# An audio tower on one core: the norms' products, the gathered rows' scaling and the last sums shared out anew between GpSimd and VectorE, chunk by chunk, and every engine's order drawn up anew

## The chip, the cores and the metric

The kernel runs on one core of one Trainium2 chip. Its time is in device microseconds of that core, and the time that counts is the median of several runs. The core has TensorE (PE, matmuls), VectorE (DVE), ScalarE (ACT), GpSimd (POOL) and SyncE (SP, which issues the plain DMAs). Each runs its own instructions in order, and semaphores tie them together.

## The reference

The input is x of 128 sequences, 125 frames and 128 channels. Five stages follow one another, and after all but the first the result is added to what went in; each of them begins with a layer norm.

```python
windows = user_batch[:, idx, :]                       # 8 taps over the frames
out = jax.nn.relu(jnp.einsum('blfd,fd,fdk->blk', windows, filt, W) + b_k)
...
# attention 0: a scan along the tokens
A_bar = jnp.exp(-jax.nn.softplus(delta)); u = (1.0 - A_bar) * Bm * x_proj
_, h = lax.associative_scan(_scan_combine, (A_bar, u), axis=1)
return (C * h) @ Wy + by
...
# feed-forward 0: 8 binary gates per token choose the signs of a 64 x 64 matrix
gate = bin_gate(jax.nn.sigmoid(einsum('hbi,ei->hbe', xh, proj_w) + proj_b))
w = jnp.einsum('hbe,heio->hbio', gate, weight)
y = jnp.einsum('hbi,hbio->hbo', jnp.sign(xh), jnp.sign(w)) * scale
...
# attention 1: causal, with phases: cos and sin of tanh projections, cumulated over the tokens
# feed-forward 1: gelu(x @ W1), a router that takes the best of 8 experts, its matrix Wd[e], its probability
```

## The kernel before

**Chunks.** The 128 sequences are 16 chunks of 8 sequences with 117 tokens each. A chunk goes through a FRONT (convolution, norm 1, scan attention, norm 2, gates) and a BACK (second residual sum, norm 3, phase attention, norm 4, experts). Between them lies a sort. The 8 gates make 256 patterns, and every token has to be multiplied with the sign matrix of its pattern. So the tokens' signs are scattered to DRAM, sorted by pattern (GpSimd, indirect DMAs), read back in strips, multiplied with their matrices, stored, and gathered again (GpSimd). This goes by two groups of 8 chunks. Group 0's strips are 0 to 11, group 1's are 12 to 23. A strip cannot be loaded before the last scatter of its group, and the first gather of a group waits for its last strip's store.

**Jobs.** All work is cut into jobs, each named by its engine and a word, and numbered here behind a dot: `POOL norm3.4` is GpSimd's `norm3` for chunk 4. The ones that matter:

- `norm1` to `norm4` on GpSimd raise the sums of squares to the power -0.5 (tiles `rstd_a`, `rstd_b`; L1523). Before them stand the centred values on VectorE (`xc`, L1140; the job is `norm1`, the tail of `y`, `h3` or `attend`), the squares on ScalarE, and their sum on VectorE (`squared`, tile `ss`, L1149). After them, `xn1` to `xn4` multiply the centred values with rstd (L626, the same line on either engine), and `turn1` to `turn4` transpose that on TensorE (L706) and copy it in two parts (ScalarE, then VectorE, tile `xt_lo`).
- `scatter0`, `scatter1` (L1545) and `gather0`, `gather1` (L1554): four indirect DMAs each, so eight of each kind per chunk.
- `ysum` (L1559): the gathered rows times `scale`. `h3` on VectorE (L1407) adds the kept residual, centres it, and needs `attend` of two chunks earlier.
- `h5` (L1569): the last sum of a chunk, before its store.
- On TensorE: `conv`, `x`, `b`, `delta`, `c`, `y` of the front; `table` (the matrices), `slots`, `turn_strip` (L846) and `block_y` (L856) of the sort; `enc`, `value`, `phase`, `score`, `attend`, `up0`, `up1`, `logits_t`, `logits`, `down0` to `down3` (L922), `turn_gate` and `bias` of the back. VectorE picks the expert out of each `down` by twelve predicated copies per chunk (L1316).

**What sets the order.** The order is neither written out nor left to a compiler. `planned()` simulates the five engines at build time: each job has a duration, a due time (fourth number of its row in the tables FRONT, BACK, SORT, ...) and jobs to wait for. Whenever an engine is free it takes, of what is ready, the job with the earliest due time. The lists that come out are each engine's program. The results of TensorE's jobs go to four PSUM slots, which the same plan hands out.

`ELSEWHERE` moves a job of a range of chunks to another engine; in the kernel before:

```python
ELSEWHERE = {
    "POOL hid_lo0": ("DVE hid_lo0", 1.17, 762.6, range(0, 16)),
    "POOL hid_lo1": ("DVE hid_lo1", 1.39, -384.7, range(0, 16)),
    "POOL xn1": ("DVE xn1", 0.69, -299.9, range(0, 16)),
    "POOL xn2": ("DVE xn2", 0.69, 335.6, range(0, 16)),
}
```

Of the kernel before, what the change touches and what calls it, by code (L numbers as in the profile page):

```python
# [63 lines left out]
    ("SP load_x", 0.1, 3.0, 14.6, "", "ACT frames_hi 2, POOL frames_lo 2"),  # L64
    ("ACT frames_hi", 1.04, 0, 1071.1, "SP load_x", "PE conv 2"),
    ("POOL frames_lo", 2.41, 0, 186.6, "ACT frames_hi", ""),
    ("PE conv", 6.76, 0, 323.5, "POOL frames_lo", ""),
    ("ACT odd", 1.04, 0, 58.5, "PE conv", "DVE conv 1"),
    ("DVE conv", 1.35, 0, -621.5, "ACT odd", "PE turn 1"),
    ("PE turn", 0.7, 0, -45.8, "DVE conv", ""),  # L70
    ("ACT turn", 0.58, 0, -414.3, "PE turn", "DVE y 2"),
    ("DVE norm1", 1.59, 0, 216.0, "ACT turn", "POOL xn1 1"),
# [104 lines left out]
    ("ACT block_gates", 0.5, 0, -172.6, "PE block_gates", ""),  # L177
# [1516 lines left out]
```

## Time and profile before

| what | value |
|---|---|
| time, median of 3 runs | 920.32 us (915.29 to 921.23) |
| the profiled execution's own time | 918.41 us |
| its span, first to last instruction | 916.6 us |
| mean granted TensorE clock | 0.831 |
| busy: TensorE, VectorE, ScalarE, GpSimd | 774.3, 631.9, 468.7, 500.6 us |

The profile is of one execution. Busy time says how long an engine computed; waiting, and the issuing of DMAs, is not in it. The table of stretches gives busy time between two points in time; a wait's releaser is what ended the idle time before an instruction. The granted clock is the share of TensorE's full 2.4 GHz; it has two levels here, full and half.

### The profile page before, as it was taken

The numbers are of one execution on the slowest core, as the hardware profiler recorded it, in microseconds if no ns is written. First come the engines' busy times: TensorE is split into PE (matmuls) and PEld (weight loads), VectorE is DVE, ScalarE is ACT, GpSimd is POOL, SyncE is SP. The second block draws the span as 40 slices with busy tenths as digits, with TensorE's granted clock in tenths as the row PEclk, the third lists the DMA queues.
The fourth block names the chain that finished last, engine by engine and source line by source line (L and its number), as shares of the span: only waits on it lengthen the run. The fifth ranks groups of instructions, "written<-read, shape, count | busy, mean of one in ns | idle before, by whom it ended". The sixth has DMA issues, their size and how long they took to land.

```text
span 916.6 us, 15785 instructions
## 1 busy us (share of the span) xinstructions
PE 774.3 (84%) x5708; PEld 594.0 (65%) x5708; DVE 631.9 (69%) x1255; ACT 468.7 (51%) x645; POOL 500.6 (55%) x417
## 2 busy tenths in 40 slices
PE   4868789989798598838759797799999999999985
PEld 3746667767577476626647575677777777777653
DVE  5658787888567552346455854547999999998854
ACT  2434365565543337624744543766565666665420
POOL 5513143233688850288788878858676767232110
PEclk9967797998577568555658988798999999999987
...
DMA packets 29293, 46.85 MB, mean 51 GB/s; under 512 B 7832, under 2 KB 11800, under 8 KB 28936
## 3 DMA queue, kind: packets, MB, share of 16 engines
q1 hardware_dynamic: 21024, 41.95, 15.1%
...
q8 instruction: 47, 0.77, 0.3%
...
## 4 chain that ended last, share of the span: by engine, by line
PE 35%; POOL 20%; issue 12%; ACT 4%; DMA 3%; SPq 2%; DVE 1%; POOLq 0%; ACTq 0%; DVEq 0%
PE slot L922 17%; POOL xs_sorted L1545 11%; POOL yg L1554 4%; PE slot L717 3%; PE slot L905 3%; PE slot L893 2%; POOL rstd_a L1523 2%; ACT frames_or_hid L1090 2%; PE slot L870 1%; PE slot L911 1%; DMA staged<-xs_sorted 1%; SPq L685 1%; PE slot L878 1%; DMA y_sorted<-staged 1%; PE slot L935 1%
## 5 line engine op out<-in xcount | busy, mean ns | idle before, releaser
L1554 POOL DMA_INDIRECT yg<-y_sorted,place x128 | 135.5, 1058 | 54.6 <-issue 41.4
L1545 POOL DMA_INDIRECT xs_sorted<-xs,place x128 | 135.0, 1054 | 39.1 <-issue 37.7
L1316 DVE COPY_PREDICATED slot<-expert_bit,slot 117x512 f32<-117x512 int32 (+2 forms) x192 | 90.4, 471 | 24.9 <-PE slot L922 20.1
L922 PE MATMUL slot<-w_hi,frames_or_hid_hi 128*117 128x512 f32 x256 | 105.3, 411 | 0.0
L922 PE MATMUL slot<-w_lo,frames_or_hid_hi 128*117 128x512 f32 x256 | 102.1, 399 | 0.0
L922 PE MATMUL slot<-w_hi,frames_or_hid_lo 128*117 128x512 f32 x256 | 101.9, 398 | 0.0
L1523 POOL TENSOR_TENSOR rstd_b<-ss_b,power 117x8 f32<-117x8 f32 x32 | 53.4, 1669 | 83.1 <-DVE ss_b L1149 82.9
L1523 POOL TENSOR_TENSOR rstd_a<-ss_a,power 117x8 f32<-117x8 f32 x32 | 55.0, 1718 | 53.3 <-DVE ss_a L1149 53.2
L1528 POOL TENSOR_TENSOR frames_or_hid_lo<-frames_or_hid,frames_or_hid_hi 128x1000 fp32r<-128x1000 f32 x16 | 37.7, 2356 | 68.1 <-ACT frames_or_hid_hi L977 64.6
L1569 POOL TENSOR_TENSOR h<-h_bias,picked 117x512 f32<-117x512 f32 x16 | 24.7, 1543 | 90.7 <-DVE h_bias L1444 90.6
L1090 ACT ACTIVATE frames_or_hid<-slot,kept 128x936 f32<-128x936 f32 x32 | 33.2, 1037 | 64.4 <-PE slot L717 64.4
L729 PE MATMUL slot<-frames_or_hid_hi,taps_hi 128*128 128x472 f32 x128 | 51.6, 403 | 13.7 <-POOL frames_or_hid_lo L1528 13.3
L717 PE MATMUL slot<-xt_hi_a,w_hi 64*128 64x468 f32 x160 | 47.0, 581 | 10.9 <-DVE xt_lo_a L1153 8.9
L922 PEld LDWEIGHTS slot<-w_hi,frames_or_hid_lo 128*117 128x117 f32 x256 | 46.6, 182 | 14.2
L922 PEld LDWEIGHTS slot<-w_hi,frames_or_hid_hi 128*117 128x117 f32 x256 | 46.9, 183 | 13.1 <-issue 0.7
L922 PEld LDWEIGHTS slot<-w_lo,frames_or_hid_hi 128*117 128x117 f32 x256 | 46.7, 183 | 12.2
L729 PE MATMUL slot<-frames_or_hid_lo,taps_hi 128*128 128x472 f32 x128 | 49.8, 389 | 0.0
L729 PE MATMUL slot<-frames_or_hid_hi,taps_lo 128*128 128x472 f32 x128 | 49.6, 388 | 0.0
L1399 DVE TENSOR_TENSOR frames_or_hid_lo<-frames_or_hid,frames_or_hid_hi 128x936 fp32r<-128x936 f32 x32 | 42.3, 1322 | 10.4 <-ACT frames_or_hid_hi L1097 9.8
L706 PE MATMUL slot<-kept,xn_b 117*128 117x117 f32 x128 | 22.4, 306 | 26.0 <-POOL xn_b L626 13.1
L982 ACT ACTIVATE odd_or_qphase<-slot,kept 64x936 f32<-64x936 f32 x16 | 16.6, 1038 | 50.6 <-PE slot L729 50.6
L717 PE MATMUL slot<-xt_hi_a,w_lo 64*128 64x468 f32 x160 | 38.8, 477 | 0.0
...
## 6 DMA issues: line engine op xcount, KB each, us to landing
...
xs_sorted<-xs,place POOLq DMA_INDIRECT x128
```

The lines of the kernel that those rows point to most:

```text
L717: mm = pe.matmul(ps(job, c)[:, h, 0:COLS], w(name)[rows(h), k * P:k * P + P], norm[n][part][rows(h), :], start=(i == 0), stop=(i == 2))
L729: mm = pe.matmul(conv_ps(c)[:, h, :, :], tap[:, f:f + 2, :].rearrange("p f k -> p (f k)"), frame[:, c % 2, h::2, f:f + LEN + 1], start=(n ...
L905: mm = pe.matmul(ps("logits_t", c)[0:CH, 0, 0:COLS], route_w[:, k, h, :], tokens[:, k, h, :], start=(n == 0), stop=(n == 7))
L922: mm = pe.matmul(ps(name, c)[0:LEN, i, :], tokens[:, k, s % 2, cols(s // 2)], w("w_down")[:, down], start=(n == 0), stop=(n == 5))
L1090: act.activation(hid[:, k, :, :], halves(ps(name, c)), ACT.Gelu, bias=par("b_up")[:, k:k + 1]).then_inc(drains(name, c), 1)
L1316: dve.copy_predicated(pairs[:, :, :, 0, :], mask, pairs[:, :, :, 1 << k, :]).then_inc(select_dve, 1)
L1399: dve.tensor_tensor(hid_lo[:, k, :, :], hid[:, k, :, :], hid_hi[:, k, :, :].bitcast(F32), ALU.subtract).then_inc(hid_lo_ready, 1)
L1523: pool.tensor_tensor(tok(norm[n]["rstd"]), tok(norm[n]["ss"]), tok(power), ALU.pow).then_inc(rstd_ready[n], 1)
L1528: pool.tensor_tensor(frames_lo[:, c % 2, :, :], frames[:, c % 2, :, :], frames_hi[:, c % 2, :, :].bitcast(F32), ALU.subtract).then_inc(fra ...
L1545: pool.indirect_dma_start(xs_dram[g % 2], bass.IndirectOffsetOnAxis(place[0:LEN, q:q + 1], 0), xs[0:LEN, c * SEQS + 2 * p + h, :], None).t ...
L1554: pool.indirect_dma_start(yg[c % 2][0:LEN, 2 * p + half_, :], None, y_dram[g], bass.IndirectOffsetOnAxis(place[0:LEN, q:q + 1], 0)).then_i ...
L1569: pool.tensor_tensor(tok(h5[c % 2]), tok(h4_bias), tok(picked), ALU.add).then_inc(h5_ready, 1)
```

## The change

The code of the jobs stays as it is. Changed are the numbers from which the order is planned, and which engine does four kinds of job:

- `xn1`, `xn2`: of chunks 0 to 7 now on GpSimd, of 8 to 15 on VectorE as before.
- `xn3`, `xn4`, `ysum`, `h5`: of chunks 0 to 5 now on VectorE, of 6 to 15 on GpSimd as before.
- All due times, many durations of the plan by a few hundredths, and the spacing of chunks, so that all five queues are arranged anew.

```diff
-    ("POOL norm2", 1.78, 0, 117.2, "DVE squared2", "POOL xn2 1"),
+    ("POOL norm2", 1.71, 0, 636.5, "DVE squared2", "POOL xn2 1"),
...
-FRONT_EACH, BACK_FROM, BACK_EACH = 66.69, 1291.8, 49.83
+FRONT_EACH, BACK_FROM, BACK_EACH = 82.98, 1679.5, 140.42
 
 SORT_DUE = (
-    (518.6, (-601.7, 36.59), (752.1, 52.04), (-295.2, 42.29)),
-    (1052.1, (-155.3, 13.77), (1503.6, 18.51), (485.6, 8.98)),
+    (632.4, (-1020.5, 46.24), (635.5, 84.31), (-211.1, 63.12)),
+    (1296.3, (217.8, 3.64), (1509.5, 12.86), (926.3, 23.58)),
 )
 
 ELSEWHERE = {
-    "POOL hid_lo0": ("DVE hid_lo0", 1.17, 762.6, range(0, 16)),
-    "POOL hid_lo1": ("DVE hid_lo1", 1.39, -384.7, range(0, 16)),
-    "POOL xn1": ("DVE xn1", 0.69, -299.9, range(0, 16)),
-    "POOL xn2": ("DVE xn2", 0.69, 335.6, range(0, 16)),
+    "POOL hid_lo0": ("DVE hid_lo0", 1.17, 954.9, range(0, 16)),
+    "POOL hid_lo1": ("DVE hid_lo1", 1.39, 848.3, range(0, 16)),
+    "POOL h5": ("DVE h5", 0.74, 322.2, range(0, 6)),
+    "POOL ysum": ("DVE ysum", 0.79, -785.4, range(0, 6)),
+    "POOL xn1": ("DVE xn1", 0.69, -823.0, range(8, 16)),
+    "POOL xn2": ("DVE xn2", 0.69, 350.8, range(8, 16)),
+    "POOL xn3": ("DVE xn3", 0.69, 246.1, range(0, 6)),
+    "POOL xn4": ("DVE xn4", 0.69, -969.8, range(0, 6)),
 }
```

In the changed file lines after the tables have numbers higher by 4: L1558 there is L1554 here.

**GpSimd, from the first gather on** (an x4 is one half of a chunk). Before:

```order
L1554 DMA yg<-y_sorted,place 117x64 x16
L1559 TENSOR_TENSOR ysum<-yg,kept 117x512
L1523 TENSOR_TENSOR rstd_b<-ss_b,power 117x8
L1554 DMA yg<-y_sorted,place 117x64 x4
L1559 TENSOR_TENSOR ysum<-yg,kept 117x512
L1523 TENSOR_TENSOR rstd_a<-ss_a,power 117x8
L626 TENSOR_TENSOR xn_a<-xc_a,rstd_a 117x512
L1554 DMA yg<-y_sorted,place 117x64 x4
L1523 TENSOR_TENSOR rstd_a<-ss_a,power 117x8
L626 TENSOR_TENSOR xn_a<-xc_a,rstd_a 117x512
L1559 TENSOR_TENSOR ysum<-yg,kept 117x512
L1554 DMA yg<-y_sorted,place 117x64 x12
```

And in the changed kernel, from the same gather:

```order
L1558 DMA yg<-y_sorted,place 117x64 x16
L1527 TENSOR_TENSOR rstd_b<-ss_b,power 117x8
L1558 DMA yg<-y_sorted,place 117x64 x4
L1527 TENSOR_TENSOR rstd_a<-ss_a,power 117x8
L1558 DMA yg<-y_sorted,place 117x64 x8
L1527 TENSOR_TENSOR rstd_a<-ss_a,power 117x8
L1558 DMA yg<-y_sorted,place 117x64 x8
L1549 DMA xs_sorted<-xs,place 24576x64 x20
L1527 TENSOR_TENSOR rstd_b<-ss_b,power 117x8
L1527 TENSOR_TENSOR rstd_a<-ss_a,power 117x8
L1549 DMA xs_sorted<-xs,place 24576x64 x8
L1558 DMA yg<-y_sorted,place 117x64 x4
```

The products of `ysum` and `xn` are gone from it; DMAs and norms follow one another in nearly the order of before.

**VectorE, around the scan of chunk 2** (L1352 is the scan, L1357 the product `c.2`). Before:

```order
L1153 TENSOR_TENSOR xt_lo_b<-slot,xt_hi_b 128x468
L626 TENSOR_TENSOR xn_b<-xc_b,rstd_b 117x512
L1347 SCALAR_TENSOR_TENSOR drive_or_ang<-th_or_enc,drive_or_ang 128x936
L1352 SCALAR_TENSOR_TENSOR state_or_score<-decay_or_phase,drive_or_ang 128x936
L1165 TENSOR_TENSOR zed_hi<-slot,kept 117x64
L1167 TENSOR_TENSOR zed_gate<-slot,zed_hi 117x64
L1169 SCALAR_TENSOR_TENSOR bits<-zed_gate,kept 117x64
L1171 TENSOR_REDUCE digits<-bits 117x16
L1173 TENSOR_TENSOR onehots<-smalls,digits 117x256
L626 TENSOR_TENSOR xn_a<-xc_a,rstd_a 117x512
L1357 SCALAR_TENSOR_TENSOR state_or_score<-slot,kept,state_or_score 128x936
```

In the changed kernel:

```order
L1157 TENSOR_TENSOR xt_lo_b<-slot,xt_hi_b 128x468
L1351 SCALAR_TENSOR_TENSOR drive_or_ang<-th_or_enc,drive_or_ang 128x936
L1356 SCALAR_TENSOR_TENSOR state_or_score<-decay_or_phase,drive_or_ang 128x936
L1169 TENSOR_TENSOR zed_hi<-slot,kept 117x64
L1171 TENSOR_TENSOR zed_gate<-slot,zed_hi 117x64
L1173 SCALAR_TENSOR_TENSOR bits<-zed_gate,kept 117x64
L1175 TENSOR_REDUCE digits<-bits 117x16
L1177 TENSOR_TENSOR onehots<-smalls,digits 117x256
L1361 SCALAR_TENSOR_TENSOR state_or_score<-slot,kept,state_or_score 128x936
```

`xn2.1` (tile `xn_b`) and `xn1.3` (tile `xn_a`) have left VectorE's queue here.

**TensorE, where the strips of group 1 begin.** Before, behind down0.2 and down1.2:

```order
L922 MATMUL slot<-w_lo,frames_or_hid_hi 117x512
L922 MATMUL slot<-w_hi,frames_or_hid_lo 117x512
L706 MATMUL slot<-kept,xn_b 128x117 x4
L846 MATMUL slot<-smalls,staged 128x128 x16
L922 MATMUL slot<-w_hi,frames_or_hid_hi 117x512
```

In the changed kernel, behind attend.3:

```order
L939 MATMUL slot<-kept,gate_t 117x256 x2
L897 MATMUL slot<-val,state_or_score 117x65 x8
L850 MATMUL slot<-smalls,staged 128x128 x16
L909 MATMUL slot<-frames_or_hid_hi,route_w 64x468 x2
L909 MATMUL slot<-frames_or_hid_lo,route_w 64x468 x2
L909 MATMUL slot<-frames_or_hid_hi,route_w 64x468 x2
L909 MATMUL slot<-frames_or_hid_lo,route_w 64x468 x2
L860 MATMUL slot<-table_room,strip_xt 64x64 x64
L850 MATMUL slot<-smalls,staged 128x128 x16
L915 MATMUL slot<-kept,odd_or_qphase 117x16 x4
L860 MATMUL slot<-table_room,strip_xt 64x64 x64
L850 MATMUL slot<-smalls,staged 128x128 x16
```

The first strips stood behind down0.2, down1.2 and turn4.3 (and behind enc.4, value.4, logits_t.2, phase.4 and logits.2 ahead of those); now all of these come behind the first strips, value.4 behind the last. down2.2, down3.2, score.4, bias.2, attend.4, up1.3, enc.5, logits_t.3, phase.5 and logits.3, which stood among the strips, now come behind the last one. Around group 0's last scatter GpSimd's norm2.12 and frames_lo.15 stand behind scatter1.7 instead of ahead of it, and in every back chunk TensorE's value comes behind up0 instead of ahead of logits_t, and turn3 behind turn_gate instead of ahead of it in chunks where it stood so.

## Rows read from the trace of the kernel before

**Rows 1.** The page, part 1: busy us, share of the span, instructions.
```profile
PE 774.3 (84%) x5708; PEld 594.0 (65%) x5708; DVE 631.9 (69%) x1255; ACT 468.7 (51%) x645; POOL 500.6 (55%) x417
```
**Rows 2.** Busy time by stretch: its limits, length, engines, PEclk, DMA share, GB/s.
```profile
233.86:335.27 101.41, 81.42 (x616) 65.70 (x616) 61.96 (x133) 44.17 (x68) 82.62 (x71) 0.63 0.08 20
...
383.30:554.95 171.65, 129.26 (x860) 98.22 (x858) 97.68 (x231) 82.08 (x114) 140.33 (x128) 0.70 0.10 24
554.95:605.18 50.23, 40.97 (x592) 31.75 (x592) 19.85 (x39) 32.59 (x38) 40.32 (x37) 0.80 0.54 141
605.18:860.00 254.82, 250.14 (x1567) 186.01 (x1568) 230.08 (x481) 155.49 (x208) 145.77 (x120) 0.99 0.09 23
```
**Rows 3.** GpSimd's groups, 383.30 to 554.95: busy us, mean ns, idle before.
```profile
L1545 POOL DMA_INDIRECT xs_sorted<-xs,place x64 | 65.0, 1016 | 19.1 <-issue 19.1
L1554 POOL DMA_INDIRECT yg<-y_sorted,place x40 | 43.8, 1096 | 21.8 <-issue 11.3 <-DMA y_sorted<-staged 10.4 <-POOL ysum L1559 0.2
...
L1559 POOL TENSOR_TENSOR ysum<-yg,kept 117x512 f32<-117x512 bf16 x5 | 5.8, 1164 | 0.1
L626 POOL TENSOR_TENSOR xn_a<-xc_a,rstd_a 117x512 f32<-117x512 f32 x5 | 5.2, 1044 | 0.4
L626 POOL TENSOR_TENSOR xn_b<-xc_b,rstd_b 117x512 f32<-117x512 f32 x3 | 3.2, 1077 | 0.2
L1569 POOL TENSOR_TENSOR h<-h_bias,picked 117x512 f32<-117x512 f32 x2 | 2.6, 1303 | 0.1
```
**Rows 4.** GpSimd in order of time: start, us, what, idle before it.
```profile
335.30 1.68 POOL L1523 TENSOR_TENSOR rstd_b<-ss_b,power 117x8 f32<-117x8 f32 x1
...
383.30 1.08 POOL L1554 DMA_INDIRECT yg<-y_sorted,place  x1 [10.37 <-DMA y_sorted<-staged]
```
**Rows 5.** TensorE in order of time: group 1's first and last strip.
```profile
559.62 1.01 PE L846 MATMUL slot<-smalls,staged 128*128 128x128 bf16 x8 [0.68 <-DMA staged<-xs_sorted]
...
604.13 1.05 PE L856 MATMUL slot<-table_room,strip_xt 64*64 64x64 bf16 x32 [0.36 <-issue]
```
**Rows 6.** Busy time by stretch: the start, and one later front chunk.
```profile
43.00:108.12 65.12, 45.44 (x251) 34.41 (x250) 45.05 (x69) 26.54 (x36) 13.78 (x8) 0.71 0.40 138
177.07:193.39 16.32, 15.06 (x125) 11.81 (x123) 14.29 (x23) 9.76 (x16) 6.02 (x4) 1.00 0.17 48
```
**Rows 7.** VectorE in order of time, ahead of y.2.
```profile
94.22 0.68 DVE L626 TENSOR_TENSOR xn_a<-xc_a,rstd_a 117x512 f32<-117x512 f32 x1
```
**Rows 8.** VectorE's groups over the whole span.
```profile
L1316 DVE COPY_PREDICATED slot<-expert_bit,slot 117x512 f32<-117x512 int32 (+2 forms) x192 | 90.4, 471 | 24.9 <-PE slot L922 20.1
...
L1140 DVE SCALAR_TENSOR_TENSOR xc_a<-h_or_h,sum_a 117x512 f32<-117x512 f32 x32 | 27.0, 844 | 2.0 <-POOL xn_a L626 1.0
...
L626 DVE TENSOR_TENSOR xn_b<-xc_b,rstd_b 117x512 f32<-117x512 f32 x16 | 11.1, 691 | 6.1 <-PE slot L706 2.8 <-issue 1.7 <-POOL rstd_b L1523 1.5
```
**Rows 9.** GpSimd and VectorE in order of time, at 28 us.
```profile
28.46 2.33 POOL L1528 TENSOR_TENSOR frames_or_hid_lo<-frames_or_hid,frames_or_hid_hi 128x1000 fp32r<-128x1000 f32 x1 [3.50 <-ACT frames_or_hid_hi L977]
...
28.79 2.56 DVE L1140 SCALAR_TENSOR_TENSOR xc_a<-h_or_h,sum_a 117x512 f32<-117x512 f32 x1
```
**Rows 10.** Busy time by stretch, parts of one steady back chunk.
```profile
680.99:686.99 6.00, 6.00 (x29) 4.67 (x29) 5.69 (x18) 4.38 (x7) 5.65 (x5) 1.00 0.00 1
686.99:704.77 17.78, 17.23 (x125) 12.59 (x123) 16.88 (x30) 9.93 (x14) 9.92 (x10) 1.00 0.14 35
692.70:693.44 0.74, 0.74 (x7) 0.66 (x8) 0.68 (x2) 0.00 (x0) 0.45 (x1) 1.00 0.05 8
698.85:701.11 2.26, 2.26 (x22) 1.91 (x21) 2.26 (x3) 1.04 (x1) 0.62 (x1) 1.00 0.28 92
701.11:704.77 3.66, 3.66 (x27) 2.05 (x26) 3.56 (x6) 2.28 (x4) 1.16 (x1) 1.00 0.22 73
```
**Rows 11.** Busy time by stretch: group 0's twelve strips.
```profile
343.02:377.94 34.92, 27.39 (x537) 22.96 (x536) 8.72 (x13) 26.83 (x31) 3.28 (x2) 0.77 0.61 159
```
**Rows 12.** TensorE's waits, 681.06 to 799.90: us in total, times, longest.
```profile
PE slot L935 <- ACT gate_t L1112: 2.0, 5, 0.5
```

More of the change, by code:

```diff
@@ L63 @@
 FRONT = (
[L64 to L72, printed above, removed]
[10 rows of a table removed]
@@ new lines @@
+    ("PE turn", 0.7, 0, -141.5, "DVE conv", ""),
+    ("ACT turn", 0.58, 0, -271.5, "PE turn", "DVE y 2"),
+    ("DVE norm1", 1.59, 0, -213.8, "ACT turn", "POOL xn1 1"),
[10 rows of a table added]
+    ("ACT delta", 2.15, 0, 369.3, "PE delta", "DVE scan 1"),
+    ("PE b", 1.09, 0, -353.1, "DVE turn1", ""),
+    ("DVE b", 1.2, 0, 979.1, "PE b, ACT x", ""),
+    ("DVE scan", 3.51, 0, 313.0, "DVE b, ACT delta", "PE y 1"),
[12 rows of a table added]
+    ("ACT signs", 0.64, 0, -361.1, "POOL xn2", ""),
+    ("PE gates", 1.32, 0, -935.2, "DVE turn2", ""),
@@ L113 @@
-    ("POOL ysum", 1.21, 0, -641.5, "POOL gather0, POOL gather1", "DVE h3 1"),
[9 rows of a table removed]
-    ("ACT enc", 1.04, 0, 313.0, "PE enc", "PE phase 1"),
-    ("PE phase", 1.33, 0, -776.7, "ACT enc", ""),
-    ("ACT phase", 1.2, 0, 845.4, "PE phase", "ACT sin 1"),
-    ("PE value", 1.42, 0, -105.8, "DVE turn3", ""),
-    ("ACT value", 0.6, 0, -457.3, "PE value", "PE attend 1"),
-    ("DVE fold", 1.28, 0, 647.4, "ACT phase", ""),
-    ("ACT sin", 2.45, 0, -114.7, "DVE fold", "PE score 1"),
-    ("PE score", 1.29, 0, 360.1, "ACT sin", ""),
@@ L131 @@
-    ("DVE score", 1.14, 0, 206.6, "PE score", "PE attend 1"),
-    ("PE attend", 2.32, 0, -99.2, "DVE score, ACT value", ""),
-    ("DVE attend", 1.99, 0, -438.3, "PE attend", "DVE bias 2, POOL xn4 1"),
-    ("ACT squares4", 0.64, 0, 610.4, "DVE attend", "DVE squared4 1"),
[13 rows of a table removed]
-    ("ACT logits_t", 0.66, 0, -194.3, "PE logits_t", "PE logits 1"),
-    ("PE logits", 1.27, 0, -488.9, "ACT logits_t", ""),
-    ("DVE logits", 1.94, 0, -425.1, "PE logits", "DVE down3 1"),
-    ("ACT zth", 0.27, 0, 343.8, "DVE logits", ""),
@@ new lines @@
+    ("POOL gather1", 5.26, 2.0, -110.2, "POOL gather0", ""),
+    ("POOL ysum", 1.21, 0, -156.5, "POOL gather0, POOL gather1", "DVE h3 1"),
[9 rows of a table added]
+    ("ACT enc", 1.04, 0, 1115.4, "PE enc", "PE phase 1"),
+    ("PE phase", 1.36, 0, -422.3, "ACT enc", ""),
+    ("ACT phase", 1.2, 0, 1013.1, "PE phase", "ACT sin 1"),
+    ("PE value", 1.92, 0, 183.3, "DVE turn3", ""),
+    ("ACT value", 0.6, 0, -487.4, "PE value", "PE attend 1"),
+    ("DVE fold", 1.28, 0, 857.3, "ACT phase", ""),
+    ("ACT sin", 2.45, 0, -32.0, "DVE fold", "PE score 1"),
@@ new lines @@
+    ("PE score", 1.31, 0, 208.6, "ACT sin", ""),
+    ("DVE score", 1.14, 0, 716.3, "PE score", "PE attend 1"),
+    ("PE attend", 2.4, 0, -396.6, "DVE score, ACT value", ""),
+    ("DVE attend", 1.69, 0, -45.0, "PE attend", "DVE bias 2, POOL xn4 1"),
+    ("ACT squares4", 0.64, 0, 1086.4, "DVE attend", "DVE squared4 1"),
[13 rows of a table added]
+    ("ACT logits_t", 0.66, 0, -158.4, "PE logits_t", "PE logits 1"),
+    ("PE logits", 1.32, 0, -962.1, "ACT logits_t", ""),
+    ("DVE logits", 2.04, 0, 154.5, "PE logits", "DVE down3 1"),
@@ L167 @@
+    ("ACT zth", 0.27, 0, 196.1, "DVE logits", ""),
+    ("DVE prob", 2.09, 0, 1578.5, "ACT zth", "PE turn_gate 1"),
[8 rows of a table added]
+    ("PE turn_gate", 0.41, 0, 664.4, "DVE prob", ""),
+    ("ACT turn_gate", 0.27, 0, 432.5, "PE turn_gate", "PE bias 1"),
+    ("PE bias", 0.95, 0, -893.3, "ACT turn_gate", ""),
+    ("DVE bias", 0.69, 0, 840.8, "PE bias", "POOL h5 1"),
+    ("POOL h5", 1.51, 0, -294.7, "DVE bias, DVE down3", "SP store_out 2"),
+    ("SP store_out", 0.1, 3.0, 111.9, "POOL h5", ""),
 )
 SORT = (
-    ("DVE sums", 0.72, 0, 1828.0, "", ""),
@@ L170 @@
[L170 to L177 removed]
+    ("DVE sums", 0.72, 0, 1182.9, "", ""),
+    ("PE totals", 0.73, 0, -76.8, "DVE sums", ""),
```

76 lines of the change are left out of this document (34 added, 42 removed), and 102 rows, old and new, of tables (BACK, FRONT).

## The prediction

> **What bounds the kernel now.** I began with busy time per engine [rows 1]: TensorE works 84% of the span, so only its idle time and its slow clock can be won. The table of stretches [rows 2] says where they lie. From 605 to 860 us TensorE is busy 250.1 of 254.8 us: bound by TensorE. Before that it idles, 42 us in the stretch 383 to 555 alone, at a mean granted clock of 0.70 against 0.99 later. In just that stretch GpSimd is busy 140.3 of 171.7 us, and its groups [rows 3] say with what: 64 scatters (group 1's, 8 chunks), 40 gathers and some products; the "issue" gaps stand in front of each indirect DMA. Its first gather waited 10.4 us for group 0's strips [rows 4], and from there to the last scatter (ends 554.95) it never stands: **GpSimd sets this stretch**. The handovers: last scatter to first strip turned by TensorE (559.62), last strip's products (604.13), then only back work of TensorE to the end [rows 5]. Likewise from 233.9 to 335.3 [rows 2], GpSimd scatters group 0. So the end is: GpSimd's queue up to the last scatter, then strips, then all TensorE work that the order has left behind them.
>
> **The start (xn1, xn2 of chunks 0 to 7 go to GpSimd).** From 43 to 108 us TensorE is busy only 45.4 of 65.1 us, then 15.1 of 16.3 per chunk [rows 6]: latency first, throughput afterwards. In the first part VectorE's queue is in the chain: `xn1.3` (0.68 us) [rows 7] runs directly ahead of the product `c.2` on which TensorE's y.2 waits, and `xn2.1` stands a little ahead of it. Taking two of them out brings y forward by some 1.3 us a round, in two rounds, plus about 1 us around `xn1.0` and `xn1.1`: 3 to 4 us. Against it: on GpSimd they take 1.04 to 1.08 us [rows 3] rather than 0.69 [rows 8]. And the two engines disturb each other: a centring product of VectorE took 2.56 us where it met a frames_lo of GpSimd that ran until 30.79 [rows 9]. I take **-3 us**, between -5 and +1. Eight further chunks of this change nothing while TensorE sets the pace: VectorE has 14.3 of 16.3 us filled, would shed 1.4 and at worst be blocked for 2.2 more, which is 15.1.
>
> The Trainium skill (SBUF — State Buffer, "SBUF: two separate sides") says that GpSimd and a two-input VectorE operation hold one shared port pair exclusively, the loser blocking for the whole instruction. The two rows of 28 us agree: 0.84 us of work (that group's mean [rows 8]) became 2.56. By that rule each moved xn may cost VectorE its whole 1.1 us in the latency-bound rounds, and this term would come out at about +1 instead of -3.
>
> **First scatters.** The new order puts one norm2 and frames_lo.15 behind the last scatter of group 0: 1.7 us [rows 4] and 2.3 us [rows 9], so it ends 4 us sooner relative to its start. But conv.15 stands ahead of the first strip on TensorE in both orders, needs that frames_lo, and the first strip was turned at 343.02, the moment conv.15 ended. TensorE loses only turn2.12, gates.12 and code.12 in front of it and waits longer for norm1.14, which now sits two half-scatters later. I take **-1 us** of the 4 (0 to -4).
>
> **The long GpSimd stretch.** Between the first gather and the last scatter the same 40 + 64 DMAs and 9 norms stay. Out go 5 ysum (5.8 us), 5 xn3 (5.2), 3 xn4 (3.2) and 2 h5 (2.6): 16.8 us [rows 3]. VectorE takes them at about 0.7 us each [rows 8], 10 us more on an engine that is busy 97.7 of 171.7 [rows 2]: covered, unless its queue order makes GpSimd wait. The tightest place is norm3.3, behind gather1.4: it needs attend.1, h3.3 and now also fold.2 ahead of squared3.3 on VectorE; walking these jobs with their durations both sides arrive within 1 us. I charge 1 us. **-16 us** (-17 to -8).
>
> So the first strip of group 1 is ready 20 us sooner, at 539.6 instead of 559.6. TensorE gets there in time because the new order puts the strips straight behind attend.3, which ended at 538.9 in this trace, and moves eight jobs (four of chunk 2, three of chunk 4, turn4.3) behind their start.
>
> **Inside and behind the strips.** A back chunk of the steady part shows prices [rows 10]: 6.0 us for down0, down1 and turn4; 17.8 for all the rest, and in this rest 3.7 for logits_t, phase and logits, 2.3 for enc and value, 0.7 for up0. The strip stretch of before, 45.6 us from 559.6 to 605.2 [rows 5], carries the rest except value. The new one carries the 6.0, the 3.7, up0 and enc. Value counted once on either side, the difference is 17.8 - 6.0 - 3.7 - 2.3 - 0.7 = 5.1. I shorten the stretch by it, **-5 us**, to 40.5; group 0's twelve strips took 34.9 [rows 11] with less other work between them, so 38 is my floor. turn4.3 now needs norm4.3, which comes behind three gathers; it may cost 1 to 2 us (-7 to -3).
>
> Behind the last strip there is now more TensorE work: down2.2, down3.2, value.4, score.4, up1.3 and so on to logits.3. That is the 17.8 us less up0 (0.7) and turn3 (about 0.5, an estimate), which are done by then: **+16.5 us** (+16 to +19, the upper end for a lower clock).
>
> **The steady part.** Chunks 3 to 5 put xn4, h5 on VectorE, five jobs of 0.7 us in three chunks. VectorE is busy 22.6 of 23.8 us per chunk (5.7 + 16.9 [rows 10]), so about +1 us. In return turn3 now stands between turn_gate and bias on TensorE, where it stood waiting 0.2 or 0.5 us for ScalarE's gate_t, 2.0 us in five chunks [rows 12]: up to -4 over ten chunks, but VectorE allows hardly half. Together **-1 us** (-4 to +2).
>
> **The sum**: -3 - 1 - 16 - 5 + 16.5 - 1 = -9.5 us. The profiled execution took 918.41 us with a span of 916.6, so 908.9; the median of the three runs stands 1.9 us above that execution, and half of that I allow for: **909.5 us**.
>
> **Rivals.**
> 1. *The released GpSimd time returns as a wait* (no change): GpSimd stands for VectorE at norm3 and norm4, so that 7 of the 16 us come in only as waits, and the front gives nothing (+3). -9.5 + 7 + 3 = +0.5: 919.5 us, and 915 to 923 around it. For it: the forecast is a difference of large terms, 26 minus 16.5. Against: VectorE has 74 us of idle time there.
> 2. *More is won*: the whole 4 us of the first scatters, -5 in front, the strips at their floor and the gate waits gone: about -18, 901 us. For it: the mean granted clock was 0.63 and 0.70 where TensorE idled and 0.99 where it did not [rows 2], and work packed more tightly could get more of the high level.
> 3. *Slower*: VectorE's selects block GpSimd. ysum, xn and h5 sit in VectorE's queue among the selects of a chunk, twelve copies of 0.47 us [rows 8], 5.6 us; if norm3.3, norm3.4, norm4.2 and norm4.3 each wait for one such round, 22.6 us come in: -9.5 + 22.6 = +13, 932 us. It makes the kernel slower from 9.5 us of such waits on. Against: before, GpSimd waited for VectorE nowhere in this stretch [rows 3].
> 4. *The orders differ too little to matter*: DMA and issue jitter swallow it, within 1%. The three runs spread over 5.9 us.
> 5. *By the shared port* (the rule above): the front term turns to +1, 4 us above the -3: 913.5 us, a gain under 1%.
>
> **How the numbers follow.** A measurement of this kernel can hardly tell less than about 1%, 9.2 us, from no change: faster is under 911.1, slower over 929.5. Forecast 0.50 (its own range 903 to 916, about 0.36 of it under 911.1), rival 2 0.14, rival 5 0.10, rivals 1 and 4 together 0.17, rival 3 0.09. Faster: 0.36 + 0.14 = 0.50; slower 0.09; the rest, 0.41. For 8 in 10 the range reaches from rival 2 to past rival 1: 901 to 924.
>
> **What would show it.** Right: GpSimd from first gather to last scatter in 154 to 158 us without waits for VectorE; the last scatter ends near 535; the last strip's products near 580; conv.8 some 3 us sooner; a steady period of 23.4 to 23.8 us, and slightly over 24 for chunks 3 to 5. Wrong: rstd rows of GpSimd waiting for ss rows over 2 us between 380 and 535, first strips no sooner than 555, or TensorE idle behind the last strip, waiting for gelu or selects, since up0.3 and value.4 then come behind the strips on ScalarE.

## The result, and the profile after

The change makes the kernel slower, by half a percent. Over 20 runs each on the same chips the changed kernel took 921.12 us in the median (917.9 to 932.91), the kernel before 916.18 (913.35 to 922.02): ratio 1.0048, interval 1.0029 to 1.0066. The three runs shown ahead of the prediction (median 920.32) lay high. Forecast were 909.5 us, a gain of 1.2% on those three. The profiled execution of the changed kernel took 920.89 us, span 919.1, granted clock 0.842. Ratios below are to the kernel before, run on the same chip; they and their intervals leave out executions in a slower state, here the one of 932.91 us and below one each in value_ahead, xn12_vector and thin_products (there 1319.99 us), while the medians include them.

The page's first part, busy us and share of the span, which answers to [rows 1]:

```profile
PE 766.0 (83%) x5708; PEld 583.8 (64%) x5708; DVE 640.6 (70%) x1263; ACT 473.9 (52%) x646; POOL 501.1 (55%) x409
```

The stretches, limits set by the same events as in [rows 2]: group 0's scatters, first gather to last scatter of group 1, strips of group 1, what is behind them, steady part (limits, length, busy PE, PEld, DVE, ACT, POOL, clock, DMA share, GB/s):

```profile
233.33:331.49 98.16, 72.30 (x576) 57.37 (x576) 56.41 (x121) 40.90 (x63) 79.21 (x69) 0.67 0.07 18
384.27:543.04 158.77, 117.17 (x801) 88.03 (x802) 93.98 (x223) 74.10 (x107) 127.78 (x113) 0.67 0.10 24
547.74:588.40 40.66, 35.20 (x545) 27.90 (x545) 13.26 (x33) 25.69 (x31) 26.11 (x24) 0.75 0.59 153
588.40:606.84 18.44, 16.85 (x116) 12.18 (x116) 13.33 (x21) 14.22 (x17) 10.22 (x9) 1.00 0.25 56
606.84:860.00 253.16, 246.63 (x1541) 180.58 (x1541) 229.18 (x493) 158.39 (x209) 132.29 (x112) 1.00 0.08 21
```

GpSimd's stretch did shrink, from 171.7 to 158.8 us, the strips from 45.6 to 40.7, and 18.4 us of work came behind them. So far the forecast's picture holds. Six terms, each from the two profiled executions, against their forecast:

| step | forecast | measured |
|---|---|---|
| start, to the first scatter | -3 | -0.5 (233.86 to 233.33) |
| from there to the first gather | -1 | +1.5 (383.30 to 384.27 in all) |
| first gather to last scatter | -16 | -12.9 |
| strips of group 1 | -5 | -4.9 |
| TensorE's work behind the last strip | +16.5 | +18.5 |
| from down0.3 to the end | -1 | +0.8 |
| sum | -9.5 | +2.5 |

GpSimd's groups in that stretch, as in [rows 3] (busy us, mean ns, idle before):

```profile
L1549 POOL DMA_INDIRECT xs_sorted<-xs,place x64 | 67.2, 1050 | 19.2 <-issue 19.2
L1558 POOL DMA_INDIRECT yg<-y_sorted,place x40 | 45.7, 1142 | 21.2 <-issue 11.6 <-DMA y_sorted<-staged 9.6
L1527 POOL TENSOR_TENSOR rstd_a<-ss_a,power 117x8 f32<-117x8 f32 x5 | 8.3, 1667 | 0.1
L1527 POOL TENSOR_TENSOR rstd_b<-ss_b,power 117x8 f32<-117x8 f32 x4 | 6.6, 1654 | 0.0
```

All products are gone and no norm waits for VectorE, but the 104 indirect DMAs take 112.9 us instead of 108.8. Single executions differ by less than the 4 us: in the six traces with the new order and all its products (in two of them two norms have moved), the sum is 111.6 to 113.3 us. Here is one of these DMAs in order of time over all engines (start, us). VectorE's `xn4.1` begins when GpSimd's norm releases it, and GpSimd's next scatter issues 0.2 us later; it takes 1.43 us where a free one takes 0.98.

```profile
490.88 0.69 DVE L630 TENSOR_TENSOR xn_b<-xc_b,rstd_b 117x512 f32<-117x512 f32 x1 [0.31 <-POOL rstd_b L1527]
...
491.07 1.43 POOL L1549 DMA_INDIRECT xs_sorted<-xs,place  x1 [0.22 <-issue]
```

It is not the moved products alone. Of the 104 DMAs, 15 took 1.25 us or more, and each of them began while VectorE ran an instruction that reads two tiles, none of them `slot` (PSUM): six beside a moved product, three beside the sum of h3 that follows `ysum`, six beside work that VectorE did before too. The first gather is one of these last: it began inside the scan and ended 0.9 us behind it, as the scatter above ended 0.9 us behind its product:

```profile
384.08 2.11 DVE L1356 TENSOR_TENSOR_SCAN state_or_score<-decay_or_phase,drive_or_ang 128x936 f32<-128x936 f32 x1
...
384.27 2.81 POOL L1558 DMA_INDIRECT yg<-y_sorted,place  x1 [9.58 <-DMA y_sorted<-staged]
```

TensorE's waits from 455 to 560 us (us in total, times, longest):

```profile
PE slot L710 <- DVE xn_b L630: 15.1, 2, 7.7
PE slot L909 <- DVE frames_or_hid_lo L1403: 4.2, 2, 3.6
PE slot L850 <- DMA staged<-xs_sorted: 2.8, 2, 2.4
```

The two waits on `xn_b` are turn4.0 and turn4.2. Behind turn4.2's stands this, from VectorE's, GpSimd's and TensorE's order of time:

```profile
515.72 0.68 DVE L1153 TENSOR_REDUCE ss_b<-sq_b 117x8 f32<-117x520 f32 x1
...
527.35 0.98 POOL L1549 DMA_INDIRECT xs_sorted<-xs,place  x1 [0.30 <-issue]
528.36 1.67 POOL L1527 TENSOR_TENSOR rstd_a<-ss_a,power 117x8 f32<-117x8 f32 x1
530.02 1.63 POOL L1527 TENSOR_TENSOR rstd_b<-ss_b,power 117x8 f32<-117x8 f32 x1
...
532.51 0.43 PE L710 MATMUL slot<-kept,xn_b 117*128 117x117 f32 x1 [7.74 <-DVE xn_b L630]
```

norm4.2's input was ready at 516.4, yet the norm ran at 530.0, because the new order puts it behind scatter0.15, with two half-scatters of the group left where the old order had five. GpSimd never waits, so nothing of this shows on its side; it shows as 7.7 us of idle TensorE. attend.3 ended at 545.3, not at 538.9.

Last, the steady part. TensorE's waits from down0.6 to down0.12, first in the kernel before, then in the changed one:

```profile
PE slot L935 <- ACT gate_t L1112: 2.2, 6, 0.5
PE slot L928 <- DVE picked L1320: 0.3, 2, 0.2
```

```profile
PE slot L909 <- DVE frames_or_hid_lo L1403: 4.6, 6, 0.8
```

The gate waits went, as forecast, and a new one came in each of these chunks: logits_t now waits 0.76 us for hid_lo1. And the same span of six chunks, before and after:

```profile
680.99:823.61 142.62, 139.92 (x896) 103.69 (x895) 135.45 (x277) 89.56 (x122) 83.41 (x68) 1.00 0.08 21
```

```profile
678.87:824.70 145.83, 141.28 (x895) 103.12 (x894) 132.09 (x278) 91.20 (x121) 79.15 (x67) 1.00 0.08 22
```

That is 24.31 us a chunk against 23.77, or 3.2 us in six chunks, and behind them the changed kernel loses another 1.4. The table shows only +0.8 for this part because the kernel before takes 3.7 us more in another place: from down0.3 to down0.4 it needs 28.4 us, after 24.7. In part that is work and not loss, since its list has value.5 and value.6 there and the changed one value.5 alone (its value.4 stood ahead of down0.3, in the 18.4 us). The other part goes with the clock, 0.88 against 1.00 in these two rows:

```profile
605.11:633.47 28.36, 27.82 (x167) 20.87 (x163) 19.38 (x41) 15.72 (x22) 18.90 (x18) 0.88 0.14 26
```

```profile
606.84:631.54 24.70, 23.83 (x151) 17.16 (x150) 23.41 (x50) 15.15 (x20) 14.24 (x13) 1.00 0.11 27
```

### The profile page after: what moved, and what is told of

Same layout as the page of the kernel before. It is cut to its first block and busy times, and to the rows that moved or that the text cites. A ratio compares the mean times of both kernels' runs of the same rounds, so it can differ in the third digit from the quotient of the medians.

```text
span 919.1 us, 15786 instructions
## 1 busy us (share of the span) xinstructions
PE 766.0 (83%) x5708; PEld 583.8 (64%) x5708; DVE 640.6 (70%) x1263; ACT 473.9 (52%) x646; POOL 501.1 (55%) x409
## 5 line engine op out<-in xcount | busy, mean ns | idle before, releaser
L1558 POOL DMA_INDIRECT yg<-y_sorted,place x128 | 138.9, 1085 | 61.4 <-issue 50.7
L1549 POOL DMA_INDIRECT xs_sorted<-xs,place x128 | 138.1, 1079 | 43.9 <-issue 38.1
L733 PE MATMUL slot<-frames_or_hid_hi,taps_hi 128*128 128x472 f32 x128 | 53.6, 418 | 13.8 <-POOL frames_or_hid_lo L1532 13.1
L1573 POOL TENSOR_TENSOR h<-h_bias,picked 117x512 f32<-117x512 f32 x10 | 12.9, 1295 | 92.8 <-DVE h_bias L1448 92.8
L721 PE MATMUL slot<-xt_hi_a,w_hi 64*128 64x468 f32 x160 | 44.1, 543 | 11.2 <-DVE xt_lo_a L1157 9.0
L733 PE MATMUL slot<-frames_or_hid_hi,taps_lo 128*128 128x472 f32 x128 | 51.1, 399 | 0.0
L733 PEld LDWEIGHTS slot<-frames_or_hid_hi,taps_hi 128*128 128x128 f32 x128 | 26.2, 205 | 21.9 <-issue 14.9
```

Of the source, the lines that this page charges most:

```text
L721: mm = pe.matmul(ps(job, c)[:, h, 0:COLS], w(name)[rows(h), k * P:k * P + P], norm[n][part][rows(h), :], start=(i == 0), stop=(i == 2))
L733: mm = pe.matmul(conv_ps(c)[:, h, :, :], tap[:, f:f + 2, :].rearrange("p f k -> p (f k)"), frame[:, c % 2, h::2, f:f + LEN + 1], start=(n ...
L1549: pool.indirect_dma_start(xs_dram[g % 2], bass.IndirectOffsetOnAxis(place[0:LEN, q:q + 1], 0), xs[0:LEN, c * SEQS + 2 * p + h, :], None).t ...
L1558: pool.indirect_dma_start(yg[c % 2][0:LEN, 2 * p + half_, :], None, y_dram[g], bass.IndirectOffsetOnAxis(place[0:LEN, q:q + 1], 0)).then_i ...
```

## Experiments

Each but thin_products edits the planned lists and leaves all else. `put(queue, job, chunk, to, near)` takes a job out of one engine's list and puts it behind `near` in another's or the same one's (a last argument 0: ahead of it). Where TensorE's list changes, `slots_for(order)` deals the PSUM slots out anew by playing the fixed lists through with the plan's durations; on the two unedited orders it gives the slots that the kernels have.

**value ahead of logits_t again.**

```diff
+for c in range(5, CHUNKS):
+    put("PE", "value", c, "PE", ("enc", c))
+    put("ACT", "value", c, "ACT", ("enc", c))
+slot_of = slots_for(order)
```

> The changed kernel, but value of chunks 5 to 15 stands directly behind enc again on TensorE and ScalarE, ahead of logits_t, as in the kernel before. Theory A (the steady part lost its cover: in the changed kernel logits_t waits 0.8 us per chunk for hid_lo1, because value no longer stands between up1 and logits_t, while turn_gate ahead of turn3 saved only the gate_t waits): the period between two down0 falls from 24.30 to 23.4-23.8 us, the logits_t waits vanish, and the kernel ends 4 to 6 us sooner, at 915 to 917 us against 921. Theory B (the period is longer because VectorE or the norm order of GpSimd is late, the place of value is no matter): period stays at 24.2-24.3, time within 1.5 us of 921.

962.36 us, ratio 1.0501 (1.0462 to 1.0540). Both theories missed. The logits_t waits are gone, but the period is 27.8 us in most chunks and 29.4 in some, 28.2 in the mean (28.5 in the next text is a little high). One chunk in stretches, up to bias, the gap, and attend to logits, and the row of attend behind the gap:

```profile
694.58:709.63 15.05, 15.02 (x87) 11.32 (x86) 12.59 (x35) 8.55 (x12) 12.59 (x11) 1.00 0.06 9
709.63:711.63 2.00, 0.69 (x7) 0.31 (x5) 2.00 (x3) 1.97 (x3) 0.01 (x1) 1.00 0.06 8
711.63:722.39 10.76, 10.76 (x60) 7.86 (x60) 7.37 (x11) 4.10 (x8) 4.96 (x3) 0.68 0.14 45
```

```profile
711.63 0.39 PE L934 MATMUL slot<-val,state_or_score 117*117 117x65 f32 x2 [1.31 <-DVE state_or_score L1460]
```

TensorE stood 1.31 us for VectorE's score product, and after it the granted clock was 0.68 over 10.8 us, a mix of 1.2 and 2.4 GHz; ahead of it, it was 1.00. Against the 23.5 us that a chunk takes without this gap (next run), the gap accounts for 1.3 us and the clock for some 3. The product was late because the changed kernel has hid_lo0 ahead of score on VectorE, harmless only while value stands between up0 and score on TensorE.

**value and score, both.**

```diff
 for c in range(5, CHUNKS):
     put("PE", "value", c, "PE", ("enc", c))
     put("ACT", "value", c, "ACT", ("enc", c))
+    put("DVE", "score", c, "DVE", ("hid_lo0", c - 1), 0)
```

> The changed kernel with value directly behind enc (chunks 5 to 15) as in value_ahead, and score ahead of hid_lo0 on VectorE as in the kernel before. In value_ahead TensorE came to attend 1.3 us before VectorE's score product was there, and after that gap the granted clock stood at the lower level from attend to logits_t; the period was 28.5 us. Theory A (those two orders only work together: hid_lo0 ahead of score needs value between up0 and score): the gap is gone, the period is 23.4 to 23.8 us against 24.3 of the changed kernel, time 914 to 918 us. Rival (value at this place costs by itself, through a PSUM slot held longer): period stays at 26 us or more, time over 940.

915.14 us, ratio 0.9992 (0.9962 to 1.0023), 6 us under the changed kernel (5 by the ratios). Theory A holds; six chunks take 140.73 us, 23.46 each:

```profile
679.69:820.42 140.73, 140.04 (x895) 103.60 (x894) 132.02 (x276) 89.64 (x120) 79.65 (x67) 1.00 0.08 22
```

So the new places of value and score together are worth the whole slowdown. What else the new order changed in the steady part gains: 23.46 us against 23.77. That is turn_gate ahead of turn3 and, on GpSimd, norm3 ahead of xn4 and other places of gathers and h5; no run tells which of them does it. turn_gate alone doesn't:

```diff
+for c in range(3, CHUNKS - 3):
+    put("PE", "turn_gate", c, "PE", ("turn3", c + 3), 0)
+    put("ACT", "turn_gate", c, "ACT", ("turn3", c + 3), 0)
+slot_of = slots_for(order)
```

> The kernel before, with turn_gate ahead of turn3 on TensorE and ScalarE in chunks 3 to 12, nothing else. Forecast's theory: the gate_t waits of bias (2.2 us in six of them) go and the period falls from 23.77 by 0.2 to 0.4 us, 2 to 4 us in all, 913 to 915. Rival (VectorE or the chain through gelu and hid_lo1 sets the period, and turn_gate itself now waits for prob or for turn3's place): period 23.7 to 24.0, time within 1.5 us of 917.

916.18 us, ratio 0.9995 (0.9969 to 1.0021). In time the rival holds; the period is even longer, 24.1 us over six chunks. turn3 now waits, for a PSUM slot that a select of VectorE frees:

```profile
PE slot L743 <- DVE picked L1357: 4.4, 6, 0.8
```

**The start.** In the changed kernel, 16 products go back to VectorE at their places of before:

```diff
+for name, c, near in (("xn1", 0, ("squared1", 0)), ("xn1", 1, ("conv", 3)), ("xn2", 0, ("conv", 4)),
...
+    put("POOL", name, c, "DVE", near)
```

> The changed kernel, but xn1 and xn2 of chunks 0 to 7 are on VectorE again, at the places in its queue that they had before. Forecast's theory (taking them off VectorE brings the start forward): front is 3 us later, scatter0.0 starts at 236 to 237 instead of 233.3, time 922 to 925 us. Rival (on GpSimd they are dearer and block VectorE; the first rounds were slower for it): y.0 starts at 59-60 again instead of 62.2 and conv.8 at 141-142 instead of 145.5, but chunks 8 to 12 take 16.3 instead of 15.85 us each, so that scatter0.0 moves by under 1.5 us, time 919 to 922.

926.86 us (917.62 to 932.57), ratio 1.0104 (1.0046 to 1.0162). scatter0.0 starts at 237.2, as the forecast's theory said, but in the seven traces with the changed kernel's front unedited it starts anywhere between 231.2 and 239.3. The interval overlaps the changed kernel's. And the same move in the kernel before:

```diff
+for name, c, near in (("xn1", 0, ("norm1", 0)), ("xn1", 1, ("norm1", 1)), ("xn2", 0, ("norm2", 0)),
...
+    put("DVE", name, c, "POOL", near)
```

> The kernel before, with xn1 and xn2 of chunks 0 to 7 on GpSimd directly behind their norms, nothing else. Forecast's theory (off VectorE's chain the start comes forward): scatter0.0 starts 2 to 4 us before 233.9 and the kernel takes 912 to 915 us against 917. Port rival (a 1.05 to 2.7 us product on GpSimd in place of 0.69 us): no change or up to 4 us slower, 916 to 921. The granted clock of the front differs from run to run, so that the profile alone can mislead by some us and the interval of the runs decides.

916.75 us, ratio 0.9992 (0.9957 to 1.0028), scatter0.0 at 234.4. No gain is seen, and scatter0.0 starts no sooner; the interval alone would still allow 3 us. In the new order it stays open too.

**What lengthens the indirect DMAs.**

```diff
-eng.tensor_tensor(tok(norm[n]["xn"]), tok(norm[n]["xc"]), over_ch(norm[n]["rstd"]), ALU.mult)
+few = slice(0, 1 if n > 2 and c < 6 else SEQS)
+eng.tensor_tensor(tok(norm[n]["xn"])[:, few], tok(norm[n]["xc"])[:, few], over_ch(norm[n]["rstd"])[:, few], ALU.mult)
```

and the same for ysum of chunks 1 to 5: VectorE computes one of the eight sequences of these products and leaves out seven.

> The changed kernel, but VectorE's xn3, xn4 (chunks 0 to 5) and ysum (chunks 1 to 5) compute only one of eight sequences, so their products are incomplete and last 0.1 instead of 0.69 us. Theory A (each such product is released by GpSimd's norm or gather 0.2 us before GpSimd's next indirect DMA starts, and that DMA stands until the product is done, 1.43 us instead of 0.98, some 8 times): the indirect DMAs between first gather and last scatter lose 3 to 4 us (mean 1.085 to about 1.05 us), and the last scatter ends 3 to 4 us sooner, near 539.5 instead of 543.0. Rival (the DMAs are dearer for another reason, such as memory traffic or the scan and other long VectorE work): they lose under 1 us. The end moves by 0 to 3 us, since TensorE reaches the strips at 545.3.

918.40 us, ratio 1.0020 (0.9991 to 1.0049). From first gather to last scatter 154.95 instead of 158.77 us, and the groups:

```profile
L1556 POOL DMA_INDIRECT xs_sorted<-xs,place x64 | 65.9, 1030 | 19.2 <-issue 19.2
L1565 POOL DMA_INDIRECT yg<-y_sorted,place x40 | 43.1, 1078 | 22.5 <-issue 11.6 <-DMA y_sorted<-staged 10.9
```

109.0 us in the same 104 DMAs, where the changed kernel had 112.9 and no trace with its full products less than 111.6: as theory A has it. (The last scatter ends at 541.4, since this execution's first gather came 2 us later.) Twelve of the thinned products lie in this stretch. Of the 3.9 us, 0.6 are the first gather's, which met the scan later here; the rest is an estimated 0.3 us per product, out of the 1.1 that its move had taken off GpSimd.

The Trainium skill (SBUF — State Buffer, "SBUF: two separate sides") says that while VectorE runs an operation in a two-port performance mode, GpSimd is locked out of the shared port pair and can't write the descriptors of a DMA that it issues, so that the DMA looks blocked though nothing touches its data. The trace shows a delay of that kind beside plain products of two tiles, 1.43 us against 0.98 without; that the ports are the cause is not shown by these runs. The prediction used that section for VectorE against GpSimd's computing instructions and not for its DMAs.

**The products back on GpSimd**, in the changed order:

```diff
+for name, c, near in (("ysum", 0, ("gather1", 1)), ("ysum", 1, ("gather0", 2)), ("xn3", 0, ("norm3", 0)),
...
+    put("DVE", name, c, "POOL", near)
```

> The changed kernel, but ysum and xn3 of chunks 0 to 4, xn4 of chunks 0 to 2 and h5 of chunks 0 and 1 are on GpSimd again, where they stood before among gathers and scatters. Theory A (moving 16 us of them saved 12 to 13 us, the rest came back as longer indirect DMAs): first gather to last scatter takes 170 to 172 us instead of 158.8, first strip of group 1 turned near 560 instead of 547.7, and since TensorE now has its strips straight behind attend.3 it idles: the kernel takes 8 to 13 us more, 929 to 934 us. Rival (GpSimd does not set the stretch, the gain came from the order): last scatter moves by under 6 us, time under 926.

936.30 us, ratio 1.0227 (1.0194 to 1.0261), 15 us over the changed kernel and 2 over the range. First gather to last scatter 171.9 us, first strip 562.9. So GpSimd does set the stretch, and without the moved products the new order is 20 us worse than the old one. TensorE's longest wait is again turn4.2's, for norm4.2, which ran at 544.7 us:

```profile
547.60 1.01 PE L721 MATMUL slot<-kept,xn_b 117*128 117x117 f32 x4 [18.37 <-POOL xn_b L641]
```

**The products alone, in the old order**: the mirror of it in the kernel before.

```diff
+for name, c, near in (("ysum", 0, ("squared2", 15)), ("ysum", 1, ("xn2", 15)), ("xn3", 0, ("gates", 15)),
...
+    put("POOL", name, c, "DVE", near)
```

> The kernel before, with ysum and xn3 of chunks 0 to 4, xn4 of chunks 0 to 2, h5 of chunks 0 and 1 on VectorE, its order on TensorE untouched. First gather to last scatter falls from 171.7 to 158 to 160 us as in the changed kernel. Theory A (the strips then wait for TensorE, which has enc.4 to turn4.3 in front of them, 553.6 us in the trace of before, and nothing is left behind the last strip beyond what is there now): the first strip comes 4 to 7 us sooner and the kernel takes 910 to 914 us against 917. Rival (what GpSimd gives back turns into waits of the strips or a slower clock): within 2 us of 917.

906.73 us (903.31 to 910.67), ratio 0.9899 (0.9853 to 0.9945): 10 us under before and 14 under the changed kernel, more than theory A allowed. First gather to last scatter takes 159.85 us, as in the changed kernel, and TensorE's list is the old one. The three kernels from first gather to down0.3, before, after and this one:

```profile
383.30:605.10 221.80, 170.15 (x1451) 129.90 (x1449) 117.45 (x267) 114.67 (x152) 180.64 (x164) 0.72 0.20 50
```

```profile
384.30:606.80 222.50, 171.43 (x1478) 129.92 (x1477) 124.95 (x283) 115.90 (x155) 167.52 (x149) 0.72 0.21 52
```

```profile
382.60:594.50 211.90, 171.15 (x1452) 130.06 (x1451) 123.21 (x283) 114.66 (x152) 166.17 (x149) 0.71 0.21 53
```

TensorE works 170 to 171 us in all three. It idles 51.7, 51.1 and 40.8. The changed kernel gave GpSimd 13 us and gave TensorE almost none of them (0.6). With the same 15 products moved, the 104 DMAs take 109.4 us here and not 112.9, and GpSimd stands 4.8 us for VectorE (`ysum` and sums of squares) where it never stood for it in the changed kernel. So the 4 us of longer DMAs belong to the changed kernel's order, to what VectorE runs at each issue, and not to the move as such.

**The place of two norms.** First in this good kernel:

```diff
+put("POOL", "norm4", 2, "POOL", ("scatter0", 15))
+put("POOL", "norm3", 4, "POOL", ("norm4", 2))
```

> before_products with norm4.2 and norm3.4 behind scatter0.15, three scatters later, where the changed kernel has them. Theory A: turn4.2 waits some 12 us more, attend.3 ends 10 to 13 us later than 535.3, near 546 to 548, the first strip comes at 560 or later instead of 550.4 because eight jobs stand ahead of it, and most of the gain of before_products is gone: 914 to 918 us against 906.7. Rival (the place of the two norms is no matter): within 2 us of 906.7.

912.49 us, ratio 0.9958 (0.9928 to 0.9988), 6 us lost by moving two instructions of 1.65 us three half-scatters back. (This interval and that of before_products overlap at their ends; the traces, 9.0 us apart at down0.3, say the same.) The mechanism of theory A, a little smaller: 1.5 us less in the end, and the first strip 2 us sooner than expected. turn4.2:

```profile
531.27 0.43 PE L719 MATMUL slot<-kept,xn_b 117*128 117x117 f32 x1 [12.08 <-DVE xn_b L639]
```

attend.3 ended at 545.8 (10.5 us later), the first strip came at 557.7, down0.3 at 603.5 instead of 594.5. Then the reverse in the changed kernel, two half-scatters forward:

```diff
+put("POOL", "norm4", 2, "POOL", ("scatter1", 13))
+put("POOL", "norm3", 4, "POOL", ("norm4", 2))
```

> The changed kernel, but norm4.2 and norm3.4 stand behind scatter1.13 on GpSimd instead of behind scatter0.15 (two scatters earlier; in the trace of the changed kernel norm4.2's input ss_b was there at 516.4 us and norm4.2 began at 530.0, and TensorE's turn4.2 waited 7.7 us for it). TensorE's order is untouched. Theory A (late norms made TensorE idle ahead of the strips): turn4.2 starts at 521 to 523 instead of 532.5 and attend.3 ends 8 to 10 us sooner, near 536; the strips still come at 547.7, since GpSimd does the same work before its last scatter, and TensorE now idles right before them instead: down0.3 and the end move by under 1.5 us, about 921 us (without the value order). Rival (attend.3's place does set when strips are through): the end comes 4 us sooner or more.

920.78 us, ratio 1.0056 (1.0025 to 1.0087): no change in the median, as theory A says. (Its trace has down0.3 at 604.0, 2.8 us sooner than the changed kernel's, but comes from the fastest of twelve executions.) attend.3 ended at 532.8, and the idle time now stands in front of the strip:

```profile
547.43 0.37 PE L857 MATMUL slot<-smalls,staged 128*128 128x128 bf16 x2 [14.67 <-DMA staged<-xs_sorted]
```

And with work of chunk 2 put into that hole:

```diff
 put("POOL", "norm4", 2, "POOL", ("scatter1", 13))
 put("POOL", "norm3", 4, "POOL", ("norm4", 2))
+for eng, near, names in (("PE", ("attend", 3), ("down1", "down0", "logits", "logits_t")), ("ACT", ("up1", 2), ("zth", "logits_t")),
+                         ("DVE", ("logits", 2), ("down1", "down0", "prob"))):
+    for name in names:
+        put(eng, name, 2, eng, near)
+put("ACT", "squares4", 3, "ACT", ("up1", 2))
+slot_of = slots_for(order)
```

> As after_norm42_early, and besides logits_t.2, logits.2, down0.2 and down1.2 stand ahead of the first strip of group 1 on TensorE (with what belongs to them on ScalarE and VectorE), where they stood in the kernel before. Theory A (the freed GpSimd time pays only where TensorE has its work done ahead of the strips): they fill the gap before the strips, the stretch from first strip to down0.3 shrinks from 59.1 by 7 to 10 us, and the kernel takes 911 to 915 us. Rival: TensorE reaches the first strip later than 551 and nothing is won, 919 to 923.

917.04 us, ratio 1.0007 (0.9980 to 1.0033), 4 us under the changed kernel, where 6 to 10 were expected. The stretch from first strip to down0.3 shrank from 59.1 to 56.3 us, not to 49 to 52. Its two parts:

```profile
546.00:580.70 34.70, 24.87 (x505) 19.65 (x504) 7.97 (x12) 24.59 (x27) 24.82 (x23) 0.70 0.60 163
580.70:602.30 21.60, 19.97 (x119) 14.45 (x115) 14.87 (x23) 15.43 (x20) 11.76 (x10) 0.84 0.28 65
```

The strips, with less other work between them, wait for their own loads (8.8 us in seven waits), and what is left behind them runs at a clock of 0.84 instead of 1.00.

**The best of it**: before_products with turn_gate ahead of turn3 and norm3 ahead of xn4 in the steady part.

```diff
+for c in range(3, CHUNKS - 3):
+    put("PE", "turn_gate", c, "PE", ("turn3", c + 3), 0)
+    put("ACT", "turn_gate", c, "ACT", ("turn3", c + 3), 0)
+slot_of = slots_for(order)
+for c in range(5, CHUNKS - 2):
+    put("POOL", "xn4", c, "POOL", ("norm3", c + 2))
```

> before_products and besides, in the steady part, turn_gate ahead of turn3 (chunks 3 to 12, TensorE and ScalarE) and norm3 of chunk c+2 ahead of xn4 of chunk c on GpSimd (chunks 5 to 13), as the changed kernel has them. value and score stay where they were. Theory A (value_score_ahead reached 23.37 us with just these differences from the kernel before): period 23.4 to 23.5 against 23.77, 3 to 4 us less, 902 to 904 us. Rival (before_gate_first shows 23.45 to 24.25, turn3 waiting 0.6 to 0.8 us for a PSUM slot that down3's select has to free): it stays so here, 905 to 908.

902.55 us (899.15 to 906.11), ratio 0.9855 (0.9813 to 0.9897), the fastest of all, 18.6 us under the changed kernel. This interval and that of before_products overlap, so the 4 us between them are not sure by the times alone, but the period backs them: six chunks take 141.26 us, 23.54 each, against 23.77 there.

```profile
664.25:805.51 141.26, 140.02 (x895) 103.58 (x894) 132.85 (x277) 90.43 (x121) 80.49 (x67) 1.00 0.08 22
```

## Why the prediction was wrong

The time fell inside the range, the direction did not: faster was forecast, slower by half a percent came. The forecast missed by 12 us against the profiled execution, in pieces.

- **The sum.** Half of 1.9 us on top of 908.9 is 909.9, not 909.5; nothing hangs on it.
- **What bounds the kernel.** Right: GpSimd sets the long stretch (products_back, before_products), and TensorE the rest.
- **The start, -3.** Failed as stated. scatter0.0 starts at 234.2 us in the mean of seven traces with the new front, at 233.8 in five with the old one, and in the old order the move shows no gain (before_xn12_gpsimd). The forecast took a product's 0.68 us in VectorE's chain for a gain in y and set nothing against it but a lump; y.0 came at 62.2 instead of 59.7, y.2 at 94.8 instead of 96.5.
- **First scatters, -1.** The last scatter did end 3.8 us sooner, and the first strip was turned at 343.22, no sooner than before, as argued. That turn2.12, gates.12 and code.12 would then stand among the strips was in the order and not in the sum: block_y.11 ended 1.1 us later. All traces together say that this term was worse than the pair shows: from scatter0.0 to the first gather took 150.6 to 153.0 us in the eight with the new order here and 147.2 to 150.8 in the six with the old one, 3 us more in the mean.
- **The long stretch, -16.** The step that mis-sized it is "VectorE takes them at about 0.7 us each: covered". Covered on VectorE, but not without effect on GpSimd: 4 us came back as longer indirect DMAs (thin_products), in this order and not in that of before_products. The tight norm3.3 cost nothing visible; GpSimd waited for VectorE nowhere.
- **Inside the strips, -5.** Right, -4.9.
- **"TensorE gets there in time because the new order puts the strips straight behind attend.3, which ended at 538.9 in this trace."** The conclusion held by 2.4 us, the reason did not: a time was read off the old trace though the new order had moved norm4.2 behind three more half-scatters. attend.3 ended at 545.3. Behind this lies the real fault. The sum took "strips 20 us sooner" and "16.5 us of work left behind" as one gain and one price, and never asked what TensorE does with the time in between. before_products has the same GpSimd time and 10.3 us less idle time of TensorE. Not all of that is traced: in the changed kernel, two norms and four jobs of chunk 2 put back won 4 us (after_norm42_work_ahead), and the rest stays open.
- **Behind the strips, +16.5.** 18.4, inside its bounds, and at a clock of 1.00, so not for the reason given for the upper end.
- **The steady part, -1.** Wrong, and of the missed steps the one whose undoing alone wins back the slowdown (value_score_ahead). The move of value from ahead of logits_t to behind up0 was counted for the strips and forgotten here. It had covered the wait for hid_lo1; without it the period is 24.3 instead of 23.8, and with it back (and score with it) the kernel is 5 to 6 us faster. That VectorE's products of chunks 3 to 5 would cost 1 us is not borne out: down0.4 to down0.6 take 47.3 us after, 47.5 before.
- **The rivals.** Rival 1's time (919.5) is nearest, but its mechanism is not what happened: GpSimd didn't wait for VectorE at norm3 or norm4. Norms waited for GpSimd, behind scatters. Rival 5 had the start nearer (+1, measured about 0), and the disturbance that it names between the two engines shows in the indirect DMAs, where it did not look for it. Rival 3 is refuted by rows without such waits, rival 2 by the result. Rival 4 had the size, within 1%, and not the cause: the interval lies clear of no change, and runs undo it piece by piece.
- **The markers.** 154 to 158 us for GpSimd's stretch (158.8), last scatter near 535 (543.0), last strip near 580 (588.4), conv.8 3 us sooner (145.5 against 140.7, later), a period of 23.4 to 23.8 (24.3): the first narrowly missed, the next two by 8 us, conv.8 in direction, the period by 0.5 us. Chunks 3 to 5 took 23.7 to 24.7 us.
